# Straight-line code for the causal and local stages, and a feed-forward by groups of four tiles

### What is the reference?

```python
DEPTH, HEADS, DIM_HEAD, WINDOW = 6, 16, 64, 32
DIM_INNER = int(DIM * 4 * 2 / 3)                # 341

def shift_tokens(t):
    a, s = jnp.split(t, 2, -1)
    s = jnp.pad(s, ((0, 0), (1, 0), (0, 0)))[:, :-1]
    return jnp.concatenate([a, s], -1)
...
def ffn_layer(x, g, bln, W1, b1, W2, b2):
    mu = x.mean(-1, keepdims=True)
    var = ((x - mu) ** 2).mean(-1, keepdims=True)
    xn = (x - mu) / jnp.sqrt(var + 1e-05) * g + bln
    hg = xn @ W1 + b1
    a, gate = jnp.split(hg, 2, -1)
    return a * jax.nn.gelu(gate, approximate=False) @ W2 + b2
...
# each of the six layers
x = attn_layer(shift_tokens(x), ...) + x
x = ffn_layer(shift_tokens(x), ...) + x
```

### What was edited?

The loops of the causal stage over pairs, and those of the local stage over layers, cycles and tiles, are written out, so that tile and layer numbers are constants. The feed-forward works on groups of four tiles: the shifted rows come by four transfers into a buffer of their own, four tiles are normalised and transposed into one operand of 512 columns, and the first weights' columns are the stationary side, so that the 341 inner units lie on partitions in three chunks; gate and product are then made by chunk, with the bias per partition, and the product needs no transposing before the second weights. The steps of group 0, up to its transposes, stand in the attention's last two cycles in the program of each engine, and rows of the next layer are loaded as soon as the groups that they need are done. The bias `b1` is laid out by the host in three chunks per layer.

```diff
@@ -353,10 +353,7 @@
                     do(c + off, (par + off) % 2, piece)
             for c in range(CA_FIRST, CA_LOOP_FROM):
                 cycle(c, c % 2)
-            with eng.Fori(0, (CA_LOOP_TO - CA_LOOP_FROM) // 2) as i:
-                for k in range(CA_LOOP_FROM, CA_LOOP_FROM + 2):
-                    cycle(2 * i + k, k % 2)
-            for c in range(CA_LOOP_TO, CA_LAST + 1):
+            for c in range(CA_LOOP_FROM, CA_LAST + 1):
                 cycle(c, c % 2)
 
...
     return l * (per * ALL_TILES) + inside
 
 
-FF_LAG = 4
+FF_TILES = 4
+FF_GROUPS = ALL_TILES // FF_TILES
+FF_WIDTH = FF_TILES * P
...
+        var = m.sb("ff_var", [P, FF_TILES])
+        rstd = m.sb("ff_rstd", [P, 2, FF_TILES])
+        xs = m.sb("ff_xs", [P, 2, FF_TILES, P])
+        xnT = m.sb("ff_xnT", [P, FF_WIDTH])
+
+        gelu = rot[:].rearrange("p c h d -> p (c h d)")[:, 0:3 * FF_WIDTH].rearrange("p (c t) -> p c t", t=FF_WIDTH)
+        prodT = [unit[:].rearrange("p c h d -> p (c h d)")[:, 0:3 * FF_WIDTH].rearrange("p (c t) -> p c t", t=FF_WIDTH),
+                 vb[0][:].rearrange("p b j v -> p (b j v)")[:, 0:3 * FF_WIDTH].rearrange("p (c t) -> p c t", t=FF_WIDTH)]
+        yb = znT[:].rearrange("p j q -> p (j q)").rearrange("p (s t c) -> p s t c", s=2, c=P)
         ps = m.ps("lo_ps", [P, 8, 512])
         S_BANK, Z_BANK, F_BANK = 0, 2, 4
-        A_BANK, B_BANK, H_BANK, D_BANK, E_BANK = 0, 1, 2, 6, 7
+        B_BANK, E_BANK, H_BANK = 0, 1, 2
...
-                    if isinstance(c, int) and not 0 <= c + off < ALL_TILES:
-                        continue
-                    do(l, c + off, (par + off) % 2, piece)
-            for c in range(FIRST_CYCLE, LOOP_FROM):
-                cycle(c, c % 2)
-            with eng.Fori(0, (LOOP_TO - LOOP_FROM) // 4) as i:
-                for k in range(LOOP_FROM, LOOP_FROM + 4):
-                    cycle(4 * i + k, k % 2)
-            for c in range(LOOP_TO, LAST_CYCLE + 1):
-                cycle(c, c % 2)
...
+        def attention_cycle(l, do, order, c):
+
+            for piece, off in order:
+                if 0 <= c + off < ALL_TILES:
+                    do(l, c + off, (c + off) % 2, piece)
...
                 def load_rows(l, tile, par):
 
                     n = l * ALL_TILES + tile
                     sp.wait_ge(xT_done, n + 1)
-                    sp.nop(nofuse=True)
+                    if l > 0:
+                        sp.wait_ge(out_done, FF_GROUPS * (l - 1) + tile // FF_TILES + 1)
                     now, before = at(keep.y_in, tile), at(keep.y_in, tile, 1)
...
+                def load_shifted(l, g):
+
+                    s = g % 2
+                    n = FF_GROUPS * l + g
+                    at_least(sp, b_filled, n - 1)
+                    sp.wait_ge(mid_done, l * ALL_TILES + FF_TILES * (g + 1) + 1)
+                    now, before = tiles_of(keep.y_mid, g), tiles_of(keep.y_mid, g, 1)
+                    sp.dma_start(xs[:, s, :, 0:HALF], now[:, :, 0:HALF]).then_inc(xs_loaded[s], 16)
+                    sp.dma_start(xs[1:113, s, :, HALF:], now[0:112, :, HALF:]).then_inc(xs_loaded[s], 16)
+                    sp.dma_start(xs[113:P, s, :, HALF:], now[112:P - 1, :, HALF:]).then_inc(xs_loaded[s], 16)
+                    sp.dma_start(xs[0:1, s, :, HALF:], before[P - 1:P, :, HALF:]).then_inc(xs_loaded[s], 16)
+
                 load_attention(0)
...
                 def layer(l, more):
-                    load_rows(l, 0, 0)
-                    load_rows(l, 1, 1)
+                    at_least(sp, out_done, FF_GROUPS * l)
                     load_ff(l)
-                    with sp.Fori(0, ALL_TILES // 2 - 1) as i:
-                        for par in range(2):
-                            load_rows(l, 2 * i + par + 2, par)
-                            load_blocks(l, 2 * i + par, par)
-                    load_blocks(l, ALL_TILES - 2, 0)
-                    load_blocks(l, ALL_TILES - 1, 1)
+                    for tile in range(ALL_TILES):
+                        if tile + 2 < ALL_TILES:
+                            load_rows(l, tile + 2, tile % 2)
+                        if tile == ALL_TILES - 4:
+                            load_shifted(l, 0)
+                        load_blocks(l, tile, tile % 2)
+                    load_shifted(l, 1)
                     sp.wait_ge(mid_done, (l + 1) * ALL_TILES + 1)
                     if more:
                         load_attention(l + 1)
-                    sp.wait_ge(out_done, (l + 1) * ALL_TILES + 2)
-                    sp.nop(nofuse=True)
-                with sp.Fori(0, DEPTH - 1) as l:
+                    for g in range(2, FF_GROUPS):
+                        load_shifted(l, g)
+                    if more:
+                        load_rows(l + 1, 0, 0)
+                        load_rows(l + 1, 1, 1)
+                for l in range(DEPTH - 1):
                     layer(l, True)
                 layer(DEPTH - 1, False)
                 for k in range(2):
                     sp.wait_ge(vb_loaded[k], 16 * VB_DMAS * DEPTH * ALL_TILES // 2)
...
+                def root(l, g):
+                    n = FF_GROUPS * l + g
+                    pool.wait_ge(mv_done, FF_TILES * n + FF_TILES)
+                    pool.nop(nofuse=True)
+                    pool.tensor_scalar(var[:], meanvar[:, :, 1], LN_EPS, None, ALU.add).then_inc(var_done, 1)
+                    pool.wait_ge(var_done, n + 1)
+                    at_least(pool, xn_done, FF_TILES * (n - 1))
+                    pool.tensor_tensor(rstd[:, g % 2], var[:], keep.neg_half[:, 0:FF_TILES], ALU.pow).then_inc(rstd_done, 1)
+
+                def base(l, g):
+                    n = FF_GROUPS * l + g
+                    at_least(pool, out_done, n - 1)
+                    pool.nop(nofuse=True)
+                    pool.tensor_tensor(yb[:, g % 2], tiles_of(keep.y_mid, g), b2[:].rearrange("p (a c) -> p a c", a=1).broadcast_to([P, FF_TILES, P]),
+                                       ALU.add).then_inc(yb_done, 1)
+
                 make_tables(0)
-                with pool.Fori(0, DEPTH) as l:
-                    attention_steps(pool, l, attention, POOL_ORDER)
+                for l in range(DEPTH):
+                    for c in range(FIRST_CYCLE, LAST_CYCLE + 1):
+                        attention_cycle(l, attention, POOL_ORDER, c)
+                    root(l, 0)
+                    root(l, 1)
                     pool.wait_ge(mid_done, (l + 1) * ALL_TILES + 1)
                     pool.wait_ge(wf_loaded, (l + 1) * 16 * WF_DMAS)
+                    base(l, 0)
+                    base(l, 1)
                     make_tables(l + 1)
...
                         pe.wait_ge(diff_done, n + 1)
+                        if tile == 0:
+                            at_least(pe, out_done, FF_GROUPS * l)
                         hidden = mask[:, bass.ds(tile & (TILES - 1), 1)].broadcast_to([P, PAIRS, 2 * WINDOW])
                         for h in range(2):
...
+                def flip(l, g):
+                    n = FF_GROUPS * l + g
+                    pe.wait_ge(xn_done, FF_TILES * n + FF_TILES)
+                    at_least(pe, xnT_done, n)
+                    for k in range(FF_TILES):
+                        last = pe.transpose(ps[:, B_BANK, k * P:(k + 1) * P], xs[:, g % 2, k], keep.ident[:])
+                    last.then_inc(b_filled, 1)
+
+                def widen(l, g):
+                    n = FF_GROUPS * l + g
+                    pe.wait_ge(xnT_done, n + 1)
+                    for c, (o, w) in enumerate(UC):
+                        at_least(pe, prod_done, 3 * n + c - 2)
+                        for k, first in ((0, DIM_INNER + o), (1, o)):
+                            pe.matmul(ps[0:w, H_BANK + 2 * c + k, :], w1[:, first:first + w], xnT[:], start=True, stop=True).then_inc(h_filled, 1)
+
+                def narrow(l, g):
+                    n = FF_GROUPS * l + g
+                    pe.wait_ge(prod_done, 3 * n + 3)
+                    at_least(pe, out_done, n)
+                    for k in range(FF_TILES):
                         for c, (o, w) in enumerate(UC):
-                            last = pe.transpose(ps[0:w, D_BANK, c * P:(c + 1) * P], prod[:, par, o:o + w], keep.ident[:])
...
+                            last = pe.matmul(ps[:, E_BANK, k * P:(k + 1) * P], prodT[g % 2][0:w, c, k * P:(k + 1) * P], w2[0:w, c * P:(c + 1) * P],
                                              start=(c == 0), stop=(c == 2))
-                        last.then_inc(e_filled, 1)
+                    last.then_inc(e_filled, 1)
...
-                with pe.Fori(0, DEPTH) as l:
+                for l in range(DEPTH):
                     pe.wait_ge(wa_loaded, (l + 1) * 16 * WA_DMAS)
-                    attention_steps(pe, l, attention, TENSOR_ORDER)
+                    for c in range(FIRST_CYCLE, LAST_CYCLE + 1):
+                        if c == LAST_CYCLE:
+                            pe.wait_ge(diff_done, (l + 1) * ALL_TILES + 1)
+                            flip(l, 0)
```

(159 more changed lines are left out.)

62 lines of the change are left out of this document (6 added, 56 removed).

### What did one profiled run look like?

One profiled execution on the slowest core, in us unless ns is written; L12 is line 12 of the kernel. 1 busy time (PEld: TensorE's weight loads), 2 busy tenths in 40 slices (PEclk: granted clock), 3 DMA queues, 4 the chain that ended last, 5 costly groups with the idle time before them and its releaser, 6 DMA issues. The chain is left out here.

```text
span 6446.4 us, 231520 instructions
## 1 busy us (share of the span) xinstructions
PE 5614.4 (87%) x85568; PEld 3695.1 (57%) x85568; DVE 4392.2 (68%) x8640; ACT 3401.4 (53%) x6460; POOL 2720.2 (42%) x3781
## 2 busy tenths in 40 slices
PE   4999999965999978898898889888988898988897
PEld 3777777741222236666666656665666666656666
DVE  4555555556888857776777767777776776677776
ACT  2555555532888855553555455544554455545553
POOL 2000000002111136665666566656665665566665
PEclk9999999986999999999999999999999999999999
DMA  0000000000000022221222122222222122212221
GB/s 29 2 2 2 2 2 2 2 3 1 1 1 1 1 69 70 69 66 29 73 66 70 37 66 67 68 54 52 69 71 64 37 71 66 68 35 69 70 67 39
DMA packets 215506, 263.02 MB, mean 41 GB/s; under 512 B 96302, under 2 KB 111660, under 8 KB 213548
## 3 DMA queue, kind: packets, MB, share of 16 engines
q1 hardware_dynamic: 214572, 248.75, 15.1%
HBM read 27.33 MB, written 4.19 MB: 5 GB/s over the span
## 5 line engine op out<-in xcount | busy, mean ns | idle before, releaser
L1378 POOL TENSOR_TENSOR lo_rot<-lo_by_cos,lo_by_sin 128x512 f32<-128x512 f32 x768 | 968.6, 1272 | 477.5 <-DVE lo_by_sin L1597 456.5
L1467 PE MATMUL lo_ps<-lo_wqkv,lo_xT 128*128 128x512 f32 x2304 | 1138.8, 617 | 29.1 <-DVEq L1599 14.6
L1595 DVE TENSOR_TENSOR lo_by_cos<-lo_ps,lo_tables 128x512 f32<-128x512 f32 x768 | 529.1, 689 | 384.6 <-ACT lo_square L1690 259.6
L1404 POOL TENSOR_TENSOR lo_unit<-lo_rot,lo_rnorm 128x1024 f32<-128x1024 f32 x384 | 723.0, 1904 | 15.1
L994 DVE TENSOR_REDUCE fa_row_max<-fa_ps 128x1 f32<-128x512 f32 x1024 | 648.3, 684 | 99.4 <-PE fa_ps L923 90.9
L1725 ACT COPY lo_znT<-lo_ps 128x512 f32<-128x512 f32 x384 | 225.1, 586 | 820.6 <-PE lo_ps L1510 820.6
L1467 PEld LDWEIGHTS lo_ps<-lo_wqkv,lo_xT 128*128 128x128 f32 x2304 | 403.9, 196 | 360.0 <-issue 284.1
L1690 ACT ACTIVATE lo_square<-lo_ps 128x512 f32<-128x512 f32 x768 | 455.7, 593 | 260.0 <-PE lo_ps L1467 175.1
L1028 ACT ACTIVATE fa_prob<-fa_ps 128x1024 f32<-128x1024 f32 x512 | 509.2, 1024 | 118.3 <-PE fa_ps L933 73.4
L1604 DVE TENSOR_REDUCE lo_sumsq<-lo_square 128x8 f32<-128x512 f32 x768 | 491.2, 681 | 93.1 <-DVE lo_by_sin L1597 53.5
L1472 PEld LDWEIGHTS lo_ps<-ident,lo_unit 128*128 128x128 f32 x3072 | 357.7, 141 | 208.7 <-issue 192.2
(11 more groups left out here) (182 smaller groups left out, 11341.5 us busy)
## 6 DMA issues: line engine op xcount, KB each, us to landing
lo_vb<-lo_val SPq DMA_DIRECT2D x1152, 130.0 KB
lo_vb<-lo_val SPq DMA_DIRECT2D x768, 65.0 KB
lo_wqkv<-in_Wqkv SPq DMA_DIRECT2D x6, 1536.0 KB, 7.1
lo_rows<-y_in SPq DMA_DIRECT2D x192, 32.0 KB
lo_rows<-y_in SPq DMA_DIRECT2D x192, 28.0 KB
lo_wo<-in_Wo SPq DMA_DIRECT2D x6, 512.0 KB, 8.8
lo_rows<-y_in SPq DMA_DIRECT2D x192, 3.8 KB
lo_rows<-y_in SPq DMA_DIRECT2D x192, 0.2 KB
```

The costliest lines, as they stand in the source:

```text
L1378: pool.tensor_tensor(rot[:, c].rearrange("p h d -> p (h d)"), by_cos[:, c % 2], by_sin[:, c % 2], ALU.add).then_inc(rot_done[c], 1)
L1404: pool.tensor_tensor(unit[:, a:b].rearrange("p c h d -> p (c h) d"), rot[:, a:b].rearrange("p c h d -> p (c h) d"), rnorm[:, a:b].rearrang ...
L1467: last = pe.matmul(bank_of(piece), xT[par][:], wqkv[:, col:col + 512], start=True, stop=True)
L1595: dve.tensor_tensor(oc, src, table(0, 0, LOC_HD), ALU.mult).then_inc(rot_parts[c], 1)
```

### How fast was the old version?

| What | us |
|---|---|
| median of 3 runs (6430.16 to 6446.17) | 6439.47 |
| the profiled execution, its time | 6448.22 |
| the profiled execution, its span | 6446.4 |
| PE busy in the span | 5614.4 (87%) |
| DVE, ACT, POOL busy | 4392.2, 3401.4, 2720.2 |
| causal stage with its neighbours, 60 to 1270: PE busy | 1125.9 of 1210 |
| attention of one layer, 3040 to 3605: PE, DVE, ACT, POOL busy | 494.7, 394.5, 304.9, 340.1 of 565 |
| feed-forward of that layer, 3605 to 3715: the same | 97.9, 83.3, 43.1, 71.1 of 110 |

### What happened to the run time?

The kernel now needs 9.2% less time.

The changed kernel takes 5844.69 us as a median (5837.68 to 5853.05), against 6434.82 us for the kernel before: a ratio of 0.9085, 95% interval 0.906 to 0.9109, or 590 us less. The profiled execution has a span of 5847.9 us against 6446.4, so 598.5 us are to be found in the two traces.

The account below looks back on a forecast made before the run. TensorE was taken to bound attention and feed-forward; savings of 227 + 20 + 48 + 240 = 535 us gave about 5905 us, and a little kept back for queueing and instruction gaps made it 5920 us, range 5790 to 6080.

Parts of the forecast that it names:

- 247 us for the attention loops: Attention loops in six layers: 227 us from jumps that straight code lacks, plus 20 us, half of 40 hoped for.
- 48 for the causal loop: Causal stage: the 48 us that a turn's first product waits for "issue" should go in straight code.
- 240 for the feed-forward: Feed-forward with both borders: 121.7 us becomes 80; five borders save 41 us each and the last layer some 35.
- 36 jumps at 6.3 us: Attention loop on TensorE: six jumps back in each of six layers, 6.3 us each, 227 us saved.
- The slow stretch: TensorE behind each attention jump: first transposes run at half rate, costing some 1.2 us more a jump.
- The 40 us hoped for at the mask products: Attention mask products: idle pieces of about 0.25 us a cycle mostly go with register addresses, 40 us at best.
- 8.4 us of products on TensorE: Feed-forward group: six products of 512 columns, twelve of 128 and four transposes take 8.4 us on TensorE.
- allowed 9.3: Feed-forward group: normalisations (2.6 us), statistics and root delay later transposes, so some 9.3 us a group, 75 in all.
- 80 had been said: Feed-forward between two attentions: 75 us of groups plus about 5 us at the borders, 80 us.
- The way to be slower: Attention: straight code stops 5.06 us each cycle; 132 more stops cost 832 us, kernel about 7,030 us; chance of slower 0.03.

### Why was the prediction right?

The prediction was 5920 us, from 5790 to 6080; measured were 5844.7. The direction and the three places of the gain were right, and each of the three terms was a little too small: 247 us for the attention loops were 271.5, 48 for the causal loop were 68.3, 240 for the feed-forward were 258.7. What it had not seen is why TensorE stands still at a jump: it took every jump to cost that much, and the runs show that only a turn that is too long does.

**The main cause.** The larger half of the gain, some 340 of 598.5 us in the traces, comes from writing out the loops, and in the attentions most of it from TensorE's loop, whose body was too long to stay at the engine and was fetched anew behind each jump. In the old kernel the idle time of TensorE at the transposes behind the jumps of the attention loop was 180.7 us and in the changed one 8.0. With TensorE's loop of four cycles alone put back into the changed kernel, the six attentions took 236.5 us more. That it is the length of the turn and not the loop is shown by the old kernel with one change, TensorE's turn cut from four attention cycles to two: it took 6126.1 us instead of 6430.9, with 5.06 MB in the queue that carries TensorE's instructions instead of 13.22. The rest, some 260 us, comes from the new feed-forward: with all loops written out and the old feed-forward kept, the kernel took 6117.8 us, and its five feed-forwards with their borders 600.6 us, exactly those of the old kernel; the new ones took 378.0.

**The attention loops.** The prediction counted 36 jumps at 6.3 us: 5.06 us standing still and 1.2 us for the slow transposes behind it. The standstill was right: 36 x 5.06 = 182 us had been counted, and 172.7 went. The slow stretch was mis-sized: TensorE's busy time in the six attentions fell by 94 us, with the granted clock up from 0.96 to 0.99, where 36 x 1.2 = 43 us had been counted. Behind a standstill of 5.07 us the granted clock was 0.50, 1.2 GHz of 2.4, not just for the next four transposes but for some 3 us of work, and for some 6 us behind the next. The 40 us hoped for at the mask products, of which half went into the sum, were 28.0 (28.2 to 0.2), and they came back (32.0 us) with a loop of two cycles on TensorE, so they do belong to looped code, as the prediction had it; that the register addresses are the reason is not shown. The scores gave 20.2 of that back (107.1 to 127.3). Together 172.7 + 94 + 28.0 - 20.2 = 274.5 us, near the 271.5 measured. The loops of the other engines, which cost 62.7 us in the attentions when they alone were put back, stood in no term of the prediction.

**The causal loop.** Only the 48 us of standstill were counted, without the clock behind it, which was 0.98 before and 1.00 after. With the causal loop alone put back, the kernel took 5907.6 us, 63 more, with both the 49 us of standstill and the clock of 0.98.

**The feed-forward.** The prediction priced a group of four tiles at 8.4 us of products on TensorE, and allowed 9.3 because normalising four tiles at 0.65 us each would hold the next transposes. A steady group took 8.27 us without a gap: its four normalisations took 1.11 us together, and the statistics of a group run two groups ahead. VectorE's timeline in a steady group, with the wait for the root:

```profile
3411.07 0.87 DVE L1637 BATCH_NORM_STATS2 ff_stats<-ff_xs 128x6 f32<-128x128 f32 x4
3411.97 0.38 DVE L1640 BATCH_NORM_AGGREGATE ff_meanvar<-ff_stats 128x2 f32<-128x6 f32 x4
3413.91 1.11 DVE L1646 TENSOR_SCALAR ff_xs<-ff_xs,ff_meanvar,ff_rstd 128x128 f32<-128x128 f32 x4 [1.57 <-POOL ff_rstd L1428]
```

Only around the first group does the chain hold TensorE, 2.62 and 0.87 us, and the slow clock behind that costs 1.8 us more. The whole stretch between two attentions was 75.0 us where 80 had been said, and 121.7 before. Per tile the old way needed 3.11 us, and the new 2.07: the two products that shifted the rows (0.39 us of the timeline), the three transposes of the gated product (0.47) and a wait for ScalarE (about 0.2 on average) are gone, while the large products cost the same, 5.15 / 4 = 1.29 us a tile against 1.25.

**The rivals.** The way to be slower was that straight code stops in each cycle. Straight code does stop, but for less: 127.3 us in all, inside the scores, where TensorE runs through 128 products and as many loads in under 2 us. And the theory with which the experiments began, that each jump costs 7.5 us, was wrong in its general form: with TensorE alone looping by two cycles, 78 jumps made the changed kernel some 50 us quicker (5791.3 us), not 585 slower.

### What carries over to other kernels?

When an engine stands still for some microseconds at the same place in each turn of a loop, and the profile names nothing that it waited for, look at the queue that carries its instructions: if it moves the whole body in each turn, the body is too long to be kept. Shortening the turn may do as much as writing the loops out, or more: here two cycles a turn on TensorE gave 305 us in the old kernel, as much as writing out all loops of both stages, and beat straight code by some 50 us in the new one. Count with each such pause the slow clock behind it, which here cost half as much again as the pause (94 us beside 173 in the attentions, some 20 beside 48 in the causal stage).

### What did the runs show of the hardware?

A turn of 1276 TensorE instructions (products and weight loads; waits and branches are not counted) was kept and one of 2552 was not. Nor, it seems, was the causal turn of 1952 (488 products and as many loads a pair), which stood still 49.2 us at its 14 jumps and moved 30 packets more than straight code. Lengths between were not tried.

Straight code is not free of fetching: in the scores, where 128 short products follow one another, TensorE idled 127.3 us in the straight kernel and 15.7 with the kept loop. The Trainium skill, "Runtime: NRT & Kernel Launch", section "Instruction fetch mechanics", says that kernels prefer full unrolling where possible; these runs show a loop that fits to be better (5791.3 us against 5844.7), and the measurement decides.

Loops on VectorE, ScalarE and GpSimd cost 68 us by themselves (5912.6 us against 5844.7) although each of these engines has idle time; by which wait is open.
